# Decoder layer with Mamba, mLSTM cross-attention and FP4 FFN: one-square FP4 rounding, a scanned polynomial, FFN activations in pieces, convolution on VectorE alone, and a new order

### Which function is being tuned?

```python
x = x + attn(layernorm(x))    # Mamba block, then a gated MLP
x = x + xattn(layernorm(x), ctx, ctx)   # mLSTM cell, 4 heads
x = x + ffn(layernorm(x))     # FP4 weights and activations
...
# Mamba: zxbcdt = x @ in_proj_w.T; 640 channels get a causal convolution of 4 taps, then SiLU
xc = conv_general_dilated(pad(xBC), conv_w, feature_group_count=CONV_DIM)
dt = softplus(dt_raw + dt_bias); dA = exp(dt * -exp(A_log))
y = scan(h = h * dA_t + dtx_t B_t; y_t = h C_t) + D * xs
y = rms(y * silu(z)) @ out_proj_w.T
# mLSTM: D = exp(log_D - max_log_D) with log_sigmoid forget gates summed over tokens
C = (q k' / sqrt(DH)) * D; h = C / (max(|sum C|, exp(-max_log_D)) + EPS) @ v; normalised per head
# FFN, in blocks of 16 along the last dimension
scale = max(max|xb| / 6, 1e-12); xn = xb / scale
q = GRID[searchsorted(MID, |xn|)] * sign(xn) * scale    # GRID 0 .5 1 1.5 2 3 4 6
h = silu(q(x) @ q(w_gate).T) * (q(x) @ q(w_up).T); y = q(h) @ q(w_down).T
```

### What was edited?

The FP4 grid term becomes one ScalarE square, rounded to bf16 on writing, in place of an absolute value and a rectified scale-and-shift; VectorE's two rounding operations read it. The activations are quantised in eight pieces that mostly go over GpSimd, ScalarE and VectorE. The softplus polynomial is evaluated by one scan; many small VectorE operations take another form of instruction. The denominators of the heads use an absolute value from ScalarE and come before the squares are summed; the heads are scaled in one broadcast operation and a second with the weights. All five channel tiles are convolved on VectorE. TensorE's late warming matmuls are gone, PSUM banks are assigned anew, and all engines' orders change.

```diff
-PE_CONV = 1
+PIECES = ((0, None, 0, D), (1, None, 0, P), (1, None, P, P), (0, 0, *PARTS[0]), (0, 1, *PARTS[1]),
+          (1, 0, *PARTS[0]), (1, 1, PARTS[1][0], P), (1, 1, PARTS[1][0] + P, PARTS[1][1] - P))
-GRID = 1.5 * 2.0 ** 22
+GRID = 341.0 * 2.0 ** 14
+BEND = 2.0 ** 11 / 6.0 ** 0.5
...
+def softplus_tail(chain, e, s2, part, powers, coef, horner, out, sign, done):
     dve = chain.eng
-    chain.step(dve.tensor_scalar(s2, e, 2.0, None, ALU.add))
-    chain.step(dve.reciprocal(acc, s2))
-    chain.step(dve.tensor_tensor(e, e, acc, ALU.mult))
-    chain.step(dve.tensor_tensor(s2, e, e, ALU.mult))
-    chain.step(dve.tensor_scalar(acc, s2, ATANH2[4], None, ALU.mult))
-    for coef in ATANH2[3:0:-1]:
-        chain.step(dve.scalar_tensor_tensor(acc, acc, coef, s2, ALU.add, ALU.mult))
-    chain.step(dve.scalar_tensor_tensor(acc, acc, ATANH2[0], e, ALU.add, ALU.mult))
-    return out_ins(acc)
+    chain.step(dve.scalar_tensor_tensor(s2, e, 2.0, e, add, ALU.max))
+    chain.step(dve.reciprocal(s2, s2))
+    chain.step(dve.scalar_tensor_tensor(e, e, 1.0, s2, mult, mult))
+    chain.step(dve.scalar_tensor_tensor(powers[:, :, 1:], inner(e, 4), 1.0, inner(e, 4), mult, mult))
+    chain.step(dve.tensor_tensor_scan(flat(horner), flat(powers), flat(coef), 0.0, mult, add))
+    chain.step(dve.scalar_tensor_tensor(e, horner[:, :, 4], 1.0, e, mult, mult))
+    dve.scalar_tensor_tensor(out, e, sign, part, mult, add).then_inc(done, 1)
...
# ScalarE, one unit of weights
-            chain.step(act.activation(g, v, ACT.Abs, scale=BELOW))
-            act.activation(g, g, ACT.Relu, bias=m.lift_bias[:], scale=LIFT).then_inc(s[done], 1)
+            act.activation(bent(u), m.wv[:, u % RING], ACT.Square, scale=BEND).then_inc(s["wq_bent"], 1)
# VectorE, the same unit
             chain.step(dve.scalar_tensor_tensor(v, g, GRID, v, ALU.add, ALU.add))
-            dve.scalar_tensor_tensor(v, v, GRID, g, ALU.subtract, ALU.subtract).then_inc(s["wq_round"], 1)
+            dve.scalar_tensor_tensor(v, g, GRID, v, ALU.add, ALU.subtract).then_inc(s["wq_round"], 1)
...
+        def inverses(amax, scale, inv, least, done):
+            chain.settle()
+            chain.step(dve.scalar_tensor_tensor(scale, amax, SIXTH, least.to_broadcast(amax.shape), ALU.mult, ALU.max))
+            dve.reciprocal(inv, scale).then_inc(done, 1)
...
+        def head_scales(c):
+            dve.wait_ge(s["abs_ready"], c + 1)
+            chain.settle()
+            chain.step(dve.scalar_tensor_tensor(den, m.den_abs[:, here], m.sd_eps[:, c:c + 1], m.nm[:, here], ALU.add, ALU.max))
+            chain.up(dve.scalar_tensor_tensor(den, den, LN_EPS, den, ALU.mult, ALU.mult))
+        def head_sums(c):
+            dve.wait_ge(s["sq_ready"], c + 1)
+            chain.step(dve.tensor_reduce(m.sumsq[:, here], heads(m.num_sq[:, c, :], XH)[:, :, 0:XD], AX.X, ALU.add))
+            dve.scalar_tensor_tensor(den, m.sumsq[:, here], 1.0 / XD, den, ALU.mult, ALU.add).then_inc(s["den_ready"], 1)
...
# VectorE's order at the start
         time_steps()
-        weight_scales(0)
-        convolve(DVE_TILES[:1])
         decay_logs()
-        convolve(DVE_TILES[1:])
-        weight_scales(1)
-        weight_scales(2)
-        inputs(0)
+        convolve((0,))
+        convolve(range(1, NCH))
+        weight_maxima(0)
         masked_scores()
+        inputs(0)
+        inputs(1)
...
# ScalarE's order at the start
-        tap_matrices()
+        exp_steps()
         last_tap(0)
-        exp_steps()
-        pad(0)
+        last_tap(1)
         last_tap(2)
...
         silu(0)
+        silu_z(0)
+        silu_z(1)
         silu(1)
         silu(2)
         silu(3)
         silu(4)
-        silu_z(0)
-        silu_z(1)
-        exp_decays()
         exp_segments(0)
+        exp_decays()
         exp_segments(1)
...
# GpSimd's order in the middle
         scale_weights(4)
+        layer_rstd(1, 0)
         finish_weights(2)
         scale_weights(5)
+        one_out_w()
         finish_weights(3)
         finish_weights(4)
-        finish_weights(5)
-        one_out_w()
-        layer_rstd(1, 0)
-        centre_values()
+        query_deviation(0)
         residual_u(1)
...
# TensorE, late
         turn_weights(5)
-        keep_warm_late()
+        turn_xf(0)
         turn_weights(6)
...
-        turn_h(0, 0)
-        down(0, 0)
-        turn_h(0, 1)
-        turn_h(1, 0)
-        down(0, 1)
-        down(1, 0)
-        turn_h(1, 1)
-        down(1, 1)
+        turn_h(3)
+        turn_h(4)
+        down(3)
+        down(4)
+        turn_h(5)
+        down(5)
+        turn_h(6)
+        turn_h(7)
+        down(6)
+        down(7)
...
# VectorE, the end
         product(1, 1)
-        activation_raise(3)
-        activation_round(3)
-        quantise_last()
+        piece_maxima(6)
+        piece_scales(6)
+        piece_round(5)
+        scale_piece(6)
+        piece_maxima(7)
+        piece_scales(7)
+        piece_round(6)
+        finish_piece(6)
+        piece_round(7)
         output(0)
         output(1)
```

More of the change, by code:

```diff
@@ L43 @@
 K_PARTS = tuple([k for k in range(KF) if at <= K_TILES[k][0] < at + w] for at, w in PARTS)
+PIECES = ((0, None, 0, D), (1, None, 0, P), (1, None, P, P), (0, 0, *PARTS[0]), (0, 1, *PARTS[1]),
+          (1, 0, *PARTS[0]), (1, 1, PARTS[1][0], P), (1, 1, PARTS[1][0] + P, PARTS[1][1] - P))
+H_PIECES = range(3, len(PIECES))
+PIECE_TILES = {p: [k for k in range(KF) if PIECES[p][2] <= K_TILES[k][0] < PIECES[p][2] + PIECES[p][3]] for p in H_PIECES}
 GU_TILES = 2 * FF // P
@@ L231, in allot @@
     m.w_dn = (m.w_in[:, 0:KF * D].rearrange("p (k n) -> p k n", k=KF))
-    m.wv, m.wg = (sb(name, [P, RING, UNIT]) for name in ("wv", "wg"))
+    m.wv = sb("wv", [P, RING, UNIT])
+    m.wg = sb("wg", [P, RING, UNIT], BF16)
     m.w_amax, m.w_scale, m.w_inv = (sb(f"w_{name}", [P, UNITS, UNIT // QB]) for name in ("amax", "scale", "inv"))
-    m.av, m.ag = (sb(name, [P, 2, LONE]) for name in ("av", "ag"))
-    m.a_amax, m.a_scale, m.a_inv = (sb(f"a_{name}", [P, 2, LONE // QB]) for name in ("amax", "scale", "inv"))
-    m.act_amax, m.act_scale, m.act_inv = (sb(f"act_{name}", [P, 2 * C, PART // QB])
+    m.av = m.weights[:].rearrange("p c h i -> p (c h i)")[:, 0:C * (D + FF)]
+    m.ag = sb("ag", [P, C * (D + FF)], BF16)
+    m.act_amax, m.act_scale, m.act_inv = (sb(f"act_{name}", [P, len(PIECES), PART // QB])
                                           for name in ("amax", "scale", "inv"))
-    m.x_amax = sb("x_amax", [P, D // QB])
+    m.least = sb("least", [P, 1])
+    m.coef = sb("coef", [P, C * NH, 5])
+    m.powers = sb("powers", [P, C * NH, 5])
+    m.horner = sb("horner", [P, C * NH, 5])
+    m.den_abs = sb("den_abs", [P, C * XH])
     m.xf_amax = sb("xf_amax", [P, C, D // QB])
     m.tiny = sb("tiny", [P, C])
-    m.lift_bias = sb("lift_bias", [P, 1])
     m.unused = sb("unused", [P, 3])
@@ L265 @@
     "cs_ps a_ready aT_ps rmax_ready "
-    "nm_ps nm_ready arg_ps exp_ready qk_ps w_ready num_ps sq_ready den_ready rh_ready hx_ready "
-    "wq_scaled wq_v wq_lifted wq_round wq_done w_turned w_saved "
-    "act_scaled act_v act_lifted act_round xf_ready xq_ready0 xq_ready1 "
+    "nm_ps nm_ready arg_ps exp_ready qk_ps w_ready num_ps abs_ready sq_ready den_ready rh_ready hx_ready "
+    "wq_scaled wq_v wq_bent wq_round wq_done w_turned w_saved "
+    "act_scaled act_bent act_round xf_ready "
     "xT_ps xT_ready gu_ps sg_ready h_ready hT_ps hT_ready dn_ps y_ready "
-    + " ".join([f"ffn_w_in{u}" for u in range(UNITS)] + [f"hq_ready{u}" for u in range(2 * C)]))
+    + " ".join([f"ffn_w_in{u}" for u in range(UNITS)] + [f"{name}{p}" for name in ("act_v", "act_done") for p in range(len(PIECES))]))
 def weight_groups(m):
@@ L290, in weight_groups @@
     return groups
[L293 to L316, removed]
@@ L319, in stagger @@
[L319 to L328, removed]
-    dve = chain.eng
-    chain.step(dve.tensor_scalar(s2, e, 2.0, None, ALU.add))
-    chain.step(dve.reciprocal(acc, s2))
-    chain.step(dve.tensor_tensor(e, e, acc, ALU.mult))
-    chain.step(dve.tensor_tensor(s2, e, e, ALU.mult))
-    chain.step(dve.tensor_scalar(acc, s2, ATANH2[4], None, ALU.mult))
-    for coef in ATANH2[3:0:-1]:
-        chain.step(dve.scalar_tensor_tensor(acc, acc, coef, s2, ALU.add, ALU.mult))
-    chain.step(dve.scalar_tensor_tensor(acc, acc, ATANH2[0], e, ALU.add, ALU.mult))
-    return out_ins(acc)
+def softplus_tail(chain, e, s2, part, powers, coef, horner, out, sign, done):
+    dve = chain.eng
+    mult, add = ALU.mult, ALU.add
+    chain.step(dve.scalar_tensor_tensor(s2, e, 2.0, e, add, ALU.max))
[5 more added lines that the diff above has]
+    dve.scalar_tensor_tensor(out, e, sign, part, mult, add).then_inc(done, 1)
@@ L356, in program, with piece @@
     part = lambda j: slice(PARTS[j][0], PARTS[j][0] + PARTS[j][1])
[L357 to L363, removed]
+    def piece(p):
+        c, j, at, w = PIECES[p]
+        x = m.xf[:, c, at:at + w] if j is None else m.hf[:, c, at:at + w]
```

(220 more changed lines are left out.)

282 lines of the change are left out of this document (115 added, 167 removed).

### What did one profiled run look like?

How to read it: one execution, slowest core, us unless ns; L and a number is a source line. 1 busy time by engine, 2 the same in 40 slices (tenths; PEclk the granted TensorE clock), 3 DMA queues, 4 the chain that set the end, 5 groups by cost and what they waited for, 6 DMA issues and landing times.

```text
span 111.9 us, 1732 instructions; the slowest of 8 cores (106.0 to 111.9 us)
## 1 busy us (share of the span) xinstructions
PE 98.4 (88%) x572; PEld 79.9 (71%) x572; DVE 82.3 (74%) x237; ACT 54.7 (49%) x118; POOL 47.0 (42%) x65
## 2 busy tenths in 40 slices
PE   6989999988999999999997799679959979749970
PEld 6978855458888999799985699579936556434740
DVE  6812989998964899999969626879658988898101
ACT  0464671999827368670260145325756446721010
POOL 2270029999166477733797030054232034620000
PEclk9999999999999999999999769999999999995587
DMA  3799999999500000000000000000000000000101
GB/s 86 111 273 277 314 344 335 293 323 270 230 11 0 6 3 0 0 0 0 6 3 0 0 0 0 0 6 3 0 0 0 0 0 0 0 0 0 47 0 47
DMA packets 3160, 8.35 MB, mean 75 GB/s; under 512 B 464, under 2 KB 1616, under 8 KB 2896
## 3 DMA queue, kind: packets, MB, share of 16 engines
q1 hardware_dynamic: 3008, 8.20, 24.5%
q10 hardware_dynamic: 144, 0.05, 0.2%
HBM read 7.99 MB, written 0.26 MB: 74 GB/s over the span
## 4 chain that ended last, share of the span: by engine, by line
DVE 46%; PE 22%; POOL 9%; DMA 7%; issue 7%; ACT 3%; SPq 1%; POOLq 1%; ACTq 0%; DVEq 0%
DMA ffn_w<-in_ffn_w 7%; PE ps L901 7%; DVE conv L1315 4%; DVE w_amax L297 4%; PE ps L604 4%; PE ps L705 3%; PE ps L722 3%; POOL ffn_w L507 3%; DVE wv L1487 3%; DVE wv L1488 3%; DVE w_inv L300 2%; DVE w_scale L298 2%; POOL rh L525 2%; DVE wv L1521 2%; DVE hx L1465 2%
## 5 line engine op out<-in xcount | busy, mean ns | idle before, releaser
L749 PE MATMUL ps<-xnT,w_fc 128*128 128x128 f32 x128 | 14.8, 275 | 0.0
L749 PEld LDWEIGHTS ps<-xnT,w_fc 128*128 128x128 f32 x128 | 14.7, 192 | 0.1
L507 POOL TENSOR_TENSOR ffn_w<-wv,w_scale 128x704 f32<-128x704 f32 x6 | 8.9, 1483 | 7.2 <-DVE wv L1488 7.2
L887 PE MATMUL ps<-w_gu,xnT 128*128 128x384 f32 (+1 forms) x32 | 10.0, 465 | 1.1 <-ACT xnT L1010 1.1
L901 PE MATMUL ps<-w_in,steps 128*128 128x256 f32 (+1 forms) x24 | 9.2, 532 | 1.3 <-ACT steps L1134 0.6
L492 POOL TENSOR_TENSOR wv<-ffn_w,w_inv 128x704 f32<-128x704 f32 x6 | 8.8, 1474 | 1.8 <-DVE w_inv L300 1.7
L887 PEld LDWEIGHTS ps<-w_gu,xnT 128*128 128x128 f32 x32 | 5.9, 190 | 4.7 <-ACT xnT L1010 1.6
L1143 ACT ACTIVATE wg<-wv 128x704 f32<-128x704 f32 (+3 forms) x10 | 6.7, 666 | 4.8 <-POOL wv L513 3.6
L901 PEld LDWEIGHTS ps<-w_in,steps 128*128 128x128 f32 (+1 forms) x24 | 5.5, 254 | 4.3 <-issue 1.6
L525 POOL TENSOR_TENSOR rstd<-ve,minus_half 128x1 f32<-128x1 f32 x6 | 3.5, 591 | 11.4 <-DVE ve L1281 11.4
L759 PE MATMUL ps<-w_fc,hid 128*128 128x256 f32 x32 | 7.7, 388 | 0.4 <-DVE hid L1366 0.4
(11 more groups left out here) (222 smaller groups left out, 230.7 us busy)
## 6 DMA issues: line engine op xcount, KB each, us to landing
ffn_w<-in_ffn_w SPq DMA_DIRECT2D x6, 352.0 KB, 10.9
w_fc<-in_w_fc SPq DMA_DIRECT2D x1, 2048.0 KB, 20.0
w_fc<-in_w_fc SPq DMA_DIRECT2D x1, 1024.0 KB, 20.6
w_in<-in_w_z SPq DMA_DIRECT2D x1, 512.0 KB, 9.0
w_out<-in_w_out SPq DMA_DIRECT2D x1, 512.0 KB, 13.3
w_in<-in_w_rest SPq DMA_DIRECT2D x1, 384.0 KB, 6.5
w_in<-in_w_first SPq DMA_DIRECT2D x1, 264.0 KB, 5.4
x<-in_x SPq DMA_DIRECT2D x2, 128.0 KB, 2.8
```

Source lines behind the costliest of these rows:

```text
L507: pool.tensor_tensor(blocks(unit(u)), blocks(m.wv[:, u % RING]), inner(m.w_scale[:, u], QB), ALU.mult)\
L749: last = pe.matmul(to[:, tile(j)], m.w_fc1[:, kk, col:col + P], m.xnT[:, kk, tile(c)], start=(kk == 0), stop=(kk == KD - 1))
L887: last = pe.matmul(to[:, 0:w], m.xT[:, c, k, :], m.w_gu[:, k, at:at + w], start=(k == 0), stop=(k == KD - 1))
```

### How fast was the old version?

| What | Value |
|---|---|
| median, lowest and highest of 3 runs | 113.68, 112.75, 124.75 us |
| profiled execution's own time | 113.62 us |
| its span on the slowest core (core 6); range over the cores | 111.9 us; 106.0 to 111.9 us |
| granted TensorE clock, core 6; cores 1 and 3 | 0.948; 1.000 |
| busy: PE, VectorE, ScalarE, GpSimd | 98.4, 82.3, 54.7, 47.0 us |
| chain that ended last | VectorE 46%, PE 22%, GpSimd 9%, DMA 7%, issue 7% |
| gate and up matmuls (L887), 32 | 10.0 us busy |
| 26 to 38 us: PE, VectorE busy | 11.84, 8.27 us |
| 38 to 50 us: PE, VectorE busy | 11.79, 11.71 us |
| 50 to 62 us: PE, VectorE busy | 10.54, 10.42 us |
| 62 to 76 us: PE, VectorE busy; clock | 12.18, 8.96 us; 0.88 |
| 98 to 104 us: PE, VectorE busy; clock | 4.40, 5.47 us; 0.70 |

### What happened to the run time?

Change in run time: +3.0%.

| | Kernel before | Kernel after |
|---|---|---|
| median, lowest to highest | 113.88 us, 112.75 to 124.75 (4 runs) | 116.8 us, 116.57 to 117.35 (4 runs) |
| ratio after to before | | 1.0305, 95% interval 1.0186 to 1.0425 |
| profiled execution | 113.62 us, slowest span 111.9 us | 116.82 us, slowest span 115.1 us |
| granted TensorE clock, mean of a core | 0.948 to 1.000 | 0.821 to 0.840 |

The 124.75 us has no clocks on record, but it lies among the 122.18 to 127.29 us that the kernel before took, further down, in executions with most cores near 0.81; the ratio leaves it out, and so sets one clock level against the other. The lower end of its interval is 1.9% slower, so the kernel after is slower, by about 3%.

A forecast was written before the change was run, and what follows sets the result against it. VectorE and each queue's fixed order were taken to bound the kernel, with TensorE nearly full from 26 to 62 us. The sum was 113.7 - 2.8 - 2.5 - 2.5 = 105.9 us, range 102.0 to 110.0.

The forecast's parts named there:

- The other side: Gate and up projections: without warming matmuls the clock falls, 10.0 us doubles, ending near 116 us; chance of slower 0.03.
- Start: Up to ScalarE's exponentials: time steps and all convolution go ahead of the first FFN weights, taking 2.8 us off.
- Middle: Cross-attention part: earlier root, softplus scan and denominators made beside the squares save 2.7 us, of which 2.5 is kept.
- the stretch of the MLP: Between 26 and 62 us, TensorE busy 34.2 of 36 us: should keep its length and move with its start.
- The wait for the root: Cross-attention part: VectorE idles 0.92 us for a root GpSimd computes behind weight work; the root now comes before it.
- End: Last 320 columns, quantised in two pieces over three engines, ready about 1 us sooner with less ahead: 2.5 us off.
- the stall: At the end, TensorE stands behind twelve slow matmuls until 106.28 us; half of this was put down to the clock.

The follow-up runs named there:

- the gate projection split: Kernel after the change, with the second token tile's gate projection put back behind the score matmuls, as in the kernel before; 117.85 us (9 runs).

### Why was the prediction wrong?

The forecast was 105.9 us, faster by 8 us; measured were 116.8 us, slower by 3% (1.0305, interval 1.0186 to 1.0425).

**The step that failed is the clock.** The forecast summed terms at the clock of the kernel before, and took for granted that TensorE would be granted the same. It wasn't. In the kernel before, the profiled cores had means of 0.948 to 1.000; in all four executions of the kernel after all eight cores had means of 0.819 to 0.840, and in the profiled one each of them fell to 0.81 in the first 17 us. That is the main cause of the measured outcome, and three measurements show it. With all inputs zero, which kept both programs off that level, the kernel after took 108.36 us and the kernel before 113.22 us. On a chip where most cores of both kernels fell to 0.81, the kernel after took 116.68 us and the kernel before 123.74 us. And there the kernel after, in the same executions, had spans of 106.3 us (median) on cores at full clock and 113.65 us on cores at 0.81, so that the level costs it 7.35 us; for the kernel before it is 109.05 to 120.45 us, 11.4 us. The result compares a kernel at its low level with one at its full level: 4.9 us won by the change, and 7 to 8 us lost to the clock.

The Trainium skill, "TensorE: Matmul & The Clock Gate", section "Seeing it yourself", describes a peak-current limiter that takes a die to 13/16 of the clock (1.95 GHz) once three of its cores run dense matmuls, and says that operands of all zeros don't trip it. The level of 0.81 and the runs on zeros agree with it. That page advises to budget 1.95 GHz for sustained dense matmuls on all cores; the forecast worked its sum at one level only.

**What stays open is why the clock fell in every execution of the kernel after and in at most one of four of the kernel before when the result was measured.** Three changes of the schedule didn't keep it up: with the second gate projection moved to 16.6 us the clock fell at 12 to 13 us; with GpSimd idle until the convolution was over it fell at the same time; with one channel tile convolved on TensorE again it fell too. On the two chips of the experiments the kernel before fell as well (mean clock under 0.90 on 52 of 56 cores and on 40 of 56), and on the second of them the kernel after did on 42 of 72. No experiment shows that the change makes the fall likelier, and none excludes it where the result was measured.

**The other side, in the forecast, was the right kind but the wrong mechanism.** It said that without the late warming matmuls the clock would fall to 1.2 GHz in the gate and up projections, and end near 116 us. The number is close by chance. The clock fell some 60 us before the warming matmuls stood, to 0.81 and not to 0.50; and on zeros the gate and up projections ran at 1.00 without them, on all eight cores.

**The three terms, at full clock (both kernels on zeros, slowest cores), sum to 4.7 us of span instead of 7.8.**

- Start, forecast 2.8 us, measured 1.1 (1.4 on the median core). Convolution moved ahead of the weights did end earlier, by 1.2 us, and the exponentials began 1.6 us earlier. The forecast took off the whole wait for the weights (2.12 us) and their maxima and scales (1.6 us), but the time steps now ahead of the convolution have a wait of their own: VectorE stood idle 2.36 us until 8.98 for TensorE's first projection and went on at 9.65, after ScalarE's exponential, so that the convolution began at 11.49 and ended at 17.93.
- Middle, forecast 2.5 us, measured -1.0 (a lead of 1.12 us that shrank to 0.11): wrong in sign. The step that failed here is that the stretch of the MLP, with TensorE nearly full, would keep its length and move with its start. From its first to its last MLP matmul it grew from 23.2 to 25.2 us on cores at full clock and to 26.9 us on those that fell to 0.50 in it. VectorE was what it hung on. In the new forms the scale operation took a median of 614 ns where it had taken 186, and of the four rounding operations of the weights right ahead of the hidden product in VectorE's order two took 1.96 and 2.07 us, where one had taken 1.96 and the others 0.89; all these ran while GpSimd multiplied. TensorE waited 2.03 us instead of 0.22 for that product, and on four of eight cores, where the clock fell to 0.50, its next sixteen matmuls took some 5.4 us instead of 3.72. The cross-attention part after it, on which the forecast had its 2.5 us, got shorter by 0.8 us at full clock (19.6 to 18.7). The wait for the root is gone and the scan took 0.20 us, but the first tile's polynomial ended only 0.2 us sooner, as one of its operations on four columns took 1.24 us instead of 0.16 beside GpSimd.
- End, forecast 2.5 us, measured 4.6 (0.11 to 4.72), of which 1.1 us came before the last product. The forecast put only half of the stall down to the clock; it was nearly all of it. Before, twelve matmuls that took 5.89 us at 0.50 took 3.15 us on a core that stayed at 1.00, and without the fall the stretch from the last product to the last sum took 9.25 us, against 12.3 us with it. After, it took 8.8 us on every core, none of which fell before the last pieces. So the pieces and their order are worth 0.5 us of themselves, and another 3 us where they avoid the fall.

Added up from stretches without any fall, the new order is worth about 1.8 us (an estimate: 1.4 at the start, -2.0, 0.8, 1.1 and 0.5 behind it). Two cores of the kernel before with a clock of 1.000 had spans of 106.0 and 106.4 us, and cores of the kernel after at 0.994 or more on zeros 104.6 to 105.2. The rest of the 4.9 us is that the slowest core of the kernel before meets longer falls to 1.2 GHz than that of the kernel after.

### What carries over to other kernels?

A program on all cores has a price at each level of the granted clock. Read the clock line before the sum, work the sum at both levels, and compare two kernels only where their cores show the same one; cores of one execution at different levels, and runs on zero inputs, give both prices. A shorter instruction count on VectorE can be worth nothing where its operations take longer beside GpSimd's: look at the maximum of a small operation beside its median. A stretch in which TensorE is nearly full need not move with its start: look also at which engine feeds it last. Work of TensorE that was spread through the tail kept its clock here, worth 3 us, against 0.5 us for the pieces themselves.

### What was not expected of the hardware?

- The level of 0.81 need not hold for a whole die. In one execution cores 4 and 5 had 0.833 while 6 and 7 had 0.996 and 0.978; with the gate projection split, cores 0 and 1 had 0.815 while 2 and 3 had 1.000. The page of the Trainium skill named above speaks of the whole die; in these runs it came by pairs (in none of the 46 executions on real data on the two chips had a pair, cores 0 and 1, 2 and 3 and so on, one core under 0.90 and the other above 0.94), and the measurement decides.
- On two chips none of the 46 executions on real data, of either kernel or a variant, had all its cores at full clock, while three of the four executions of the kernel before that the result rests on took what it takes at full clock. That the chip decides this isn't shown, as no program ran on all of them in turn.
- The kernel before loses 11.4 us to that level and the kernel after 7.35, though both were near 88% busy on TensorE at full clock (97.8 of 111.2 us and 93.9 of 106.5 us on zeros). Why isn't shown.
